# Vision block with attention and routed experts: the down product of the tile two back between the two up products

## The edit

In `ffn`, the call of `down` for the tile two back moves from behind the second up product to a place between the first and the second. The products themselves, their waits, and the programs of the other engines stay as they are. The two first tiles have no tile two back, and what follows the last tile (`turn_hidden`, two `down`) is not touched.

```diff
                 up(j, e, w1, 0, up_ready, sil_ready)
                 if done is not None and e_done is None:
                     e_done = expert(done.n)
-                up(j, e, w2, 2, gt_ready, hid_ready)
                 if done is not None:
                     down(done, e_done)
+                up(j, e, w2, 2, gt_ready, hid_ready)
```

## What the kernel has to compute

```python
def _L0_ffn_ref(x, Wg, W1, W2, W3):
    D, F, E, K = 256, 512, 8, 2
    scores = jnp.einsum('bsd,ed->bse', x, Wg)
    topk_scores, topk_idx = jax.lax.top_k(scores, K)
    topk_probs = jax.nn.softmax(topk_scores, axis=-1)
    h1 = jnp.einsum('bsd,efd->bsef', x, W1)
    h2 = jnp.einsum('bsd,efd->bsef', x, W2)
    hidden = jax.nn.silu(h1) * h2
    expert_out = jnp.einsum('bsef,edf->bsed', hidden, W3)
    onehot = jax.nn.one_hot(topk_idx, scores.shape[-1], dtype=x.dtype)
    gating = jnp.einsum('bsk,bske->bse', topk_probs, onehot)
    return jnp.einsum('bse,bsed->bsd', gating, expert_out)

h = h + _L0_attn_ref(_layernorm(h), ...)
h = h + _L0_ffn_ref(_layernorm(h), ...)
```

## Baseline

| what | value |
|---|---|
| time, median of 3 | 749.35 us (748.01 to 750.9) |
| time of the profiled execution | 748.77 us |
| span of the profile | 747.0 us |
| TensorE busy in the span | 548.0 us (73%) |
| chain that ended last: up products (line 2073) | 15% |
| chain that ended last: down product (line 2089) | 8% |

### Its profile

One profiled execution on the slowest core, in us unless ns is written; L12 is line 12 of the kernel. 1 busy time (PEld: TensorE's weight loads), 2 busy tenths in 40 slices (PEclk: granted clock), 3 DMA queues, 4 the chain that ended last, 5 costly groups with the idle time before them and its releaser, 6 DMA issues.

```text
span 747.0 us, 17161 instructions
## 1 busy us (share of the span) xinstructions
PE 548.0 (73%) x6048; PEld 385.9 (52%) x6049; DVE 460.0 (62%) x1168; ACT 300.2 (40%) x657; POOL 206.8 (28%) x218
## 2 busy tenths in 40 slices
PE   2787888986799420357687868706999999999971
PEld 1565656654498310246566756602655565565540
DVE  1588989997781999994276977852434343443410
ACT  1126488886563320565384523201222323223220
POOL 2331222220003000000260003761444454544541
PEclk9798999998967575675579989858999999999985
DMA  4210112111138886203303096883666766766635
GB/s 123 57 57 16 44 43 72 50 28 44 48 84 207 222 198 169 87 4 60 76 4 117 5 353 238 313 177 79 141 143 148 154 154 145 164 147 153 153 71 127
DMA packets 111474, 87.31 MB, mean 117 GB/s; under 512 B 40704, under 2 KB 99760, under 8 KB 110896
## 3 DMA queue, kind: packets, MB, share of 16 engines
q1 hardware_dynamic: 72880, 70.54, 32.3%
q0 software_dynamic: 8640, 9.51, 7.6%
q10 hardware_dynamic: 29888, 6.35, 4.8%
HBM read 47.74 MB, written 36.14 MB: 112 GB/s over the span
## 4 chain that ended last, share of the span: by engine, by line
PE 46%; DVE 21%; ACT 8%; DMA 7%; issue 6%; POOL 4%; ACTq 3%; SPq 2%; POOLq 0%; DVEq 0%
PE ps L2073 15%; PE ps L2089 8%; PE ps L1759 4%; DVE arena L1258 4%; DVE arena L1340 4%; POOL expert_in L795 3%; PE ps L1960 2%; ACT arena L503 2%; PE ps L1728 2%; DVE arena L1210 2%; DMA hid_rows<-arena 2%; PE ps L1737 2%; PE ps L1777 2%; ACTq L968 2%; PE ps L1897 2%
## 5 line engine op out<-in xcount | busy, mean ns | idle before, releaser
L2073 PE MATMUL ps<-arena 128*128 x320 | 145.4, 598 | 21.2 <-DVE arena L1667 21.1
L2073 PEld LDWEIGHTS ps<-arena 128*128 128x128 f32 x320 | 61.1, 192 | 82.9 <-issue 81.1
L1677 DVE TENSOR_TENSOR arena<-arena,ps 128x512 f32<-128x512 f32 x40 | 27.5, 687 | 111.8 <-PE ps L2073 93.7
L2089 PE MATMUL ps<-arena 128*128 x320 | 79.1, 392 | 8.2 <-ACT arena L1132 6.3
L816 POOL DMA_INDIRECT acc<-arena,acc_id x40 | 63.3, 1583 | 77.0 <-DMA gate_row<-gates,gate_id 44.4
L1121 ACT COPY arena<-arena 128x512 f32<-128x512 f32 x39 | 24.1, 618 | 145.9 <-DMA arena<-hid_rows 138.4
L2089 PEld LDWEIGHTS ps<-arena 128*128 128x128 f32 x320 | 61.9, 195 | 35.6 <-issue 28.2
L1258 DVE SCALAR_TENSOR_TENSOR arena<-arena,taps 128x257 f32<-128x257 f32 x144 | 64.0, 513 | 8.3 <-ACT arena L867 8.3
L1759 PE MATMUL ps<-arena 128*128 128x257 f32 x192 | 55.4, 435 | 11.7 <-ACT arena L856 5.5
L1897 PE MATMUL ps<-arena 64*32 64x128 f32 (+1 forms) x1088 | 20.3, 283 | 48.1 <-DMA arena<-arena 44.3
L805 POOL DMA_INDIRECT gate_row<-gates,gate_id x40 | 39.1, 978 | 52.4 <-DVE gate_id L1661 42.3
(11 more groups left out here) (219 smaller groups left out, 1067.9 us busy)
## 6 DMA issues: line engine op xcount, KB each, us to landing
arena<-in_W SPq DMA_DIRECT2D x24, 512.0 KB, 10.0
hid_rows<-arena SPq DMA_DIRECT2D x39, 256.0 KB, 2.9
arena<-hid_rows SPq DMA_DIRECT2D x156, 64.0 KB
arena<-expert_in ACTq DMA_DIRECT2D x160, 32.0 KB
gram<-arena SPq DMA_DIRECT2D x16, 144.0 KB, 3.8
arena<-gram SPq DMA_DIRECT2D x4, 576.0 KB, 10.0
arena<-arena SPq DMA_DIRECT2D x16, 144.0 KB
v_rows<-h SPq DMA_DIRECT2D x16, 136.0 KB, 10.2
```

The source lines that it names most:

```text
L1677: V.tensor_tensor(o, a, b, ALU.mult).then_inc(hid_ready, 1)
L2073: last = mm(ps[:, bank + j.slot, :], xsT[:, j.slot, c * P:(c + 1) * P], w[:, ds(e, 1), c, :].rearrange("p o f -> p (o f)"), start=(c == 0) ...
L2089: last = mm(ps[:, 6, 0:C], hidT[:, j.slot, f * P:(f + 1) * P], w3[:, ds(e, 1), f, :].rearrange("p o c -> p (o c)"), start=(f == 0), stop=( ...
```

## Forecast, written ahead of the run

TensorE was taken to bound the expert stage; stalls of 31 us, plus 3 us for slow DMAs and 1 us at the last tiles, less 3 us of earlier waits, gave +32 us: 781 us, range 768 to 797.

## Timing with the edit

The kernel now needs 7.5% more time.

The change made the kernel slower: 805.42 us (median, 802.13 to 808.4) against 748.68 us, a ratio of 1.075 with a 95% interval of 1.0708 to 1.0792. That is 57 us more, where 32 us were forecast. The profiled execution took 802.13 us, its span is 800.4 us against 747.0 us.

What follows compares the result with a forecast made beforehand.

Steps and rivals of the forecast that it cites:

- a few waits: TensorE's waits in the expert stage before the change, 6.3 us in all, taken as the only time to win.
- the spare time of a tile's way: Second up product to its down: 10.32 us of TensorE's work before, 1.9 us to spare; after, only 6.88 us.
- two stalls in each stretch: Between a tile's second up product and its down, the down before and its own each stall about 0.85 us.
- the length of the way: From the end of the second up product (602.99 us) to the end of the copy into hidT (611.42 us): 8.43 us.
- The 3 us added for slow DMAs: Expert stage: spare time had hidden slow DMAs, which now count in full; 3 us added.
- the 3 us taken off for waits of before: Some of TensorE's earlier 6.3 us of waits are the same stalls, so 3 us come off the sum.
- the clock: TensorE's granted clock, expected near full with TensorE busy 5.16 of 6.0 us; a lower one is the range's long side.
- a stall of 0.85 us like the others: Stall expected ahead of each down, about 0.85 us, over some 37 tiles 31 us.
- the DMA trip: A tile's store and reads back through memory, 5.98 us from the store's issue at 604.82 to the copy at 610.80.
- The other side: Store and reads back shorten by 1.7 us as DMA load spreads differently; time stays at 749 us; the same 0.05.

## Afterwards

### Why the prediction had the direction right and the size wrong

**The main cause.** The change shortened the time between a tile's second up product and its down from 10.32 us of TensorE's work to 6.88 us, and the tile's way through memory, which takes about 9.1 us (0.27 from the end of the up product to the gating, 7.59 to the start of the copy, 1.24 from there to the down), no longer fits. TensorE, which set the pace before at 5.16 us a tile, now waits ahead of 28 of the 36 downs of tiles 2 to 37, and a tile takes 6.475 us. Four runs with the changed order, beside some 750 us for the kernel before, show it: with only one of the four reads back made, and two banks for the downs, the way shrank to 6.86 us and the time fell from 805 to 750.3 us; with two banks and the downs not waiting for the way at all (they multiply the identity in place of `hidT`) it was 743.3 us; with the down moved one tile further back, and ScalarE's result ahead of its copy, it was 759.6 us; with a second bank, which takes only the result of the down before out of the wait, it was 789.0 us. The lower clock in some stretches came with the waits and is a part of the loss: some 5 us.

**Right: what bounds, and what moves.** It was argued that TensorE is busy without a break before, so that there is nothing to gain but a few waits, and that the change cuts the spare time of a tile's way from +1.9 us to below zero, with two stalls in each stretch from a tile's second up product to its down. TensorE does stall now, and the way does set the pace. Two details differ: the +1.9 us came from one tile, and with the mean of 36 tiles the way before was 0.27 + 8.19 + 1.24 = 9.70 us, with 0.6 us to spare; and from tile 23 to tile 35 there is one longer wait in each stretch, and not two.

**Wrong: the length of the way.** The step that failed is the length of the way, put at 8.43 us to the end of the copy: "The way is 1.55 us too long, or about 1.7 us with the signal to TensorE." That is 0.85 us a tile, or 36 x 0.85 = 30.6 us from the gating of tile 2 to that of tile 38, where 44.8 us were measured. By it two tiles take 8.57 + 2 x 1.72 = 12.01 us. Measured were 2 x 6.475 = 12.95 us, and the 0.94 us divide so:

| term, for two tiles | forecast | measured | more, us |
|---|---|---|---|
| gating to copy into `hidT`, mean of 36 tiles | 7.54 | 7.59 | 0.05 |
| start of the copy to a down that waits | 0.76 | 1.24 | 0.48 |
| down and following up product | 3.44 | 3.54 | 0.10 |
| what is left over (mainly the lower clock) | 0 | 0.31 | 0.31 |

The other 0.27 us, from the end of the up product to the gating, are the same in both. The last row is a remainder and was not measured by itself; the largest piece in it is that the three downs behind the slow ones of the next paragraph began 3.2 to 3.9 us after their copies. The largest row is the second: the way was taken to end with the copy plus 0.14 us. But a down waits for two things, its `hidT` and the bank that the result of the down before must have left, and ScalarE computes that result behind the copy. That a release by the result stood among TensorE's three waits before, with 6.3 us in all, was seen and only counted as time to be won. Over 18 pairs of tiles this is 8.6 us; giving the downs two banks took 0.49 us off it (1.24 to 0.75 us). The 3 us added for slow DMAs and the 3 us taken off for waits of before cancel in the sum, and no run measured either by itself.

**Wrong: the clock.** It was expected to stay near full in the likeliest case. It did between 570 and 690 us (1.00), but not throughout; here are windows of four downs of the changed kernel (start:end us, length, busy us and count of the five engines, granted clock, DMA share, GB/s). The first and the third came after waits of 1.94 and 2.64 us, the second after none, the last after 1.99 us:

```profile
700.62:704.20 3.58, 3.58 (x9) 2.88 (x10) 0.00 (x0) 0.23 (x1) 1.70 (x2) 0.54 0.64 138
707.57:709.46 1.89, 1.89 (x10) 1.68 (x9) 0.70 (x5) 0.60 (x1) 0.74 (x1) 1.00 0.35 139
...
727.90:731.60 3.70, 3.66 (x9) 2.95 (x10) 0.00 (x0) 0.89 (x2) 1.59 (x1) 0.54 0.72 136
688.10:690.10 2.00, 2.00 (x9) 1.79 (x10) 0.00 (x0) 0.24 (x1) 1.52 (x2) 1.00 0.49 93
```

At full clock a down takes 1.9 to 2.0 us, at about half (1.2 of 2.4 GHz) 3.6 us. Three downs between tile 2 and tile 38 ran at the lower level, wholly or in part (3.26, 3.56 and 3.57 us), which with the up products behind them is some 5 us. The Trainium skill, "TensorE: Matmul & The Clock Gate", section "What's actually happening", says that the throttled clock is the default and activity releases it; the trace agrees in so far as the two slow windows above came after idle time, though a wait of 1.99 us ahead of the down at 688.10 us left it at 1.99 us, at full clock.

**Wrong: the first tiles.** Up to the gating of tile 2 they took 6.4 us more, 1.7 us of it the down of tile 0 that moved ahead of this mark, where only a stall of 0.85 us like the others had been counted. The first down waited 3.82 us for the copy, against 1.96 us in the kernel before, and then took 3.78 us at the lower clock (granted 0.50 from 524.55 to 528.12 us):

```profile
524.55 3.78 PE L2089 MATMUL ps<-arena 128*128 x8 [3.82 <-ACT arena L1121]
528.12 4.64 PE L2073 MATMUL ps<-arena 128*128 x8
```

**Close by luck: the DMA trip.** Its length was read from one tile at 7.54 us from gating to copy, while the mean of the kernel before is 8.19 us. After the change the mean is 7.59 us: the store landed sooner (its median from issue to landing went from 2.9 to 2.0 us), with a DMA share of 0.55 instead of 0.68 in the window from 600 us. That the two came so close was luck, and the 3 us added for slow DMAs were not what was missing. The Trainium skill, "DMA: Bandwidth & Descriptors", section "Latency and other measured facts", says that a lighter load on the memory makes a DMA's fixed part smaller; the two medians of the store agree with it. The reads back do not: from the issue of the last one to the copy it was 2.43 us on average before and 2.62 us after.

**The other side did not come.** The strongest case for no change in time was that the store and the reads back would shorten by 1.7 us as the load spreads. From the store's issue to the copy the mean is 7.59 - 1.55 = 6.04 us, against 5.98 us for the one tile that was read before and a mean of 8.19 - 1.59 = 6.60 us over 36 tiles: about 0.6 us shorter, a third of what it would have taken.

### What to carry to other kernels

In a pipeline through memory, write down for each tile how much work of the pacing engine lies between producing and using it; moving a product of another tile across that stretch changes this deadline even though no work is added. Compare the deadline with the way including every wait that the user of the data has, its output buffer too, and what stands in line on the engine that releases them; where the way is longer, the loop through it becomes the pace (here two tiles take the way plus one down and one up product). Read the length of the way over many tiles, and ask what the clock will do once the pacing engine has gaps.

### What the runs showed of the hardware that was not expected

With two banks in both runs, a single read of 32 partitions brought the copy 1.79 us nearer to the gating than four such reads (5.84 against 7.63 us). Three issues of 0.43 us on the queue account for 1.3 us; the rest is that the one read came sooner behind its issue than the last of four (2.23 against 2.68 us). And waits of nearly the same length ahead of a down (1.94 and 1.99 us) were followed once by a down at 3.56 us and once by one at 1.99 us.
